# Attention with a gated recurrence on eight cores: the gates' input part made for two batches at once, tanh taken from SBUF

### What does this kernel compute?

```python
# B, L, H = 16, 512, 256; 16 heads of 16; x: [16, 512, 256]
def attn(x):
    q = heads(x @ Wq)
    k_s, v_s = heads of x @ Wkv_short;  k_l, v_l = heads of x @ Wkv_long
    decay_bias = -abs(pos[None, :] - pos[:, None]) * (1 - decay_factor)
    alpha = sigmoid(mix_weight)
    out = alpha * softmax(q @ k_s.T / 4 + decay_bias) @ v_s + (1 - alpha) * softmax(q @ k_l.T / 4) @ v_l
    return out.reshape(B, L, H) @ Wo

def ffn(x):                      # a recurrence over the 16 batches
    c = broadcast(in_c, (L, H))
    for xt in x:                 # xt: [512, 256]
        ft = sigmoid(xt @ wf.T + c @ uf.T + bf)
        it = sigmoid(xt @ wi.T + c @ ui.T + bi)
        gt = tanh(xt @ wc.T + c @ uc.T + bc)
        c = ft * c + it * gt
    return tanh(einsum("tbi,oi->tbo", x, wo) + c @ uo.T + bo)

x = layernorm(x + attn(x))
return layernorm(x + ffn(x))
```

### What does the change do?

The rows' part of the gates is made once for a group (`xf`: f and i together in 512 columns, `xg`: 256 columns; 128 rows for a pair), and VectorE adds the biases, now held in all 128 partitions, on its way to SBUF (`rows_part`). The bias matmul is gone. The state's part (`cf` 512 columns, `cg` 256) is made per batch; for the second batch of a pair 64 zero rows stand ahead of the state's, so that its result lies in the partitions of its rows part. VectorE adds it to `rows_part` into `gates`, and ScalarE takes tanh within SBUF in the next quarter, after which VectorE renews the state. For batch 15 the state's part goes to the scores' PSUM banks ahead of the last `wo`, and the rows' part is accumulated onto it ahead of the last `xo`.

```diff
@@ -19,7 +19,8 @@
 G3 = 3 * H
-GATE_COLS = {"f": slice(0, H), "i": slice(H, 2 * H), "g": slice(2 * H, G3)}
+GATE_COLS = {"xf": slice(0, 2 * H), "xg": slice(2 * H, G3), "cf": slice(0, 2 * H), "cg": slice(2 * H, G3)}
 SCALE = -0.25
...
@@ -49,45 +50,31 @@
         first[n].append(("k", n + 1))
-    for g in range(len(GROUPS) - 3):
-        at = 8 * g + 9
-        a, b = GROUPS[g]
-        second[at] += [("wo", g)]
-        second[at + 2] += [("xo", g)]
-        second[at + 5] += [("st", a)]
-        second[at + 8] += [("st", b)]
-    second[58] += [("xt", 6)]
-    second[59] += [("xo", 6)]
-    second[60] += [("st", 12)]
-    second[61] += [("wo", 7)]
-    second[62] += [("st", 13), ("xt", 7)]
-    second[63] += [("xo", 7)]
-    second[64] += [("st", 14)]
     for n in range(1, QUARTERS):
...
     for g in range(len(GROUPS) - 3):
-        second[8 * g + 10] += [("xt", g)]
-    for g in range(len(GROUPS) - 3):
         at = 8 * g + 9
         a, b = GROUPS[g]
-        for i, (kind, t) in enumerate((("f", a), ("i", a), ("g", a), ("f", b), ("i", b), ("g", b))):
-            second[at + 2 + i].append((kind, t))
-    for n in range(8, QUARTERS - 3, 8):
-        second[n + 1].sort(key=lambda task: task[0] == "wo")
+        second[at] += [("wo", g)]
+        second[at + 1] += [("xt", g)]
+        second[at + 2] += [("xf", g)]
+        second[at + 3] += [("cf", a)]
+        second[at + 4] += [("xg", g), ("cg", a)]
+        second[at + 5] += [("st", a), ("xo", g)]
+        second[at + 6] += [("cf", b)]
+        second[at + 7] += [("cg", b)]
+        second[at + 8] += [("st", b)]
     second[57] += [("wo", 6)]
-    second[58] += [("f", 12)]
-    first[59] += [("i", 12)]
-    second[59] += [("g", 12)]
-    second[60] += [("f", 13)]
-    first[61] += [("i", 13)]
-    second[61] += [("g", 13)]
-    second[62] += [("f", 14)]
-    first[63] += [("i", 14)]
-    second[63] += [("g", 14)]
-    second[65] += [("wo", 8), ("xt", 8), ("f", 15), ("i", 15), ("g", 15), ("xo", 8), ("st", 15), ("share", 0)]
+    second[58] += [("xt", 6)]
+    second[59] += [("xf", 6), ("xg", 6)]
+    second[60] += [("cf", 12), ("cg", 12)]
+    second[61] += [("st", 12), ("wo", 7), ("cf", 13), ("cg", 13)]
+    second[62] += [("xo", 6), ("st", 13), ("xt", 7)]
+    second[63] += [("xf", 7), ("xg", 7), ("cf", 14), ("cg", 14)]
+    second[64] += [("xo", 7), ("st", 14)]
+    second[65] += [("wo", 8), ("xt", 8), ("xo", 8)]
     return first, second
...
@@ -172,7 +159,8 @@
         state, keep, gain = sb("state", [NQ, H]), sb("keep", [NQ, H]), sb("gain", [NQ, H])
-        st_h, st_l = sb("st_h", [P, KC, NQ], F32R), sb("st_l", [P, KC, NQ], F32R)
+        st_h, st_l = sb("st_h", [P, KC, 2 * NQ], F32R), sb("st_l", [P, KC, 2 * NQ], F32R)
         end_h, end_l = sb("end_h", [P, KC, 2, NQ], F32R), sb("end_l", [P, KC, 2, NQ], F32R)
...
@@ -247,8 +235,7 @@
                 load_weight(n, w)
-            for row in (0, 32):
-                sp.dma_start(gates[row:row + 1, :], gate_bias.unsqueeze(0)).then_inc(small_in, 16)
+            sp.dma_start(gate_rows[:, :], gate_bias.unsqueeze(0).to_broadcast([P, G3])).then_inc(small_in, 16)
             sp.dma_start(state[:, :], in_c.unsqueeze(0).to_broadcast([NQ, H])).then_inc(small_in, 16)
...
@@ -272,8 +259,8 @@
             pool.memset(consts[:, 1:2], -0.5).then_inc(memsets, 1)
-            pool.memset(ones[:, :].bitcast(F32), 1.0).then_inc(memsets, 1)
-            pool.memset(bias_rows[:, :].bitcast(F32), 0.0).then_inc(memsets, 1)
+            pool.memset(st_h[:, :, 0:NQ].bitcast(F32), 0.0).then_inc(memsets, 1)
+            pool.memset(st_l[:, :, 0:NQ].bitcast(F32), 0.0).then_inc(memsets, 1)
...
@@ -386,15 +373,14 @@
                     act.activation(x1t_h[:, :, 0:n], src[:, 0:KC * n].rearrange("p (k n) -> p k n", k=KC), ACT.Copy).then_inc(x1t_hi, 1)
-                if kind in GATE_COLS:
-                    act.activation(gates[:, GATE_COLS[kind]], src[0:NQ, 0:H], ACT.Tanh).then_inc(done, 1)
                 if kind == "st":
                     value = src[:, 0:KC * NQ].rearrange("p (k q) -> p k q", k=KC)
-                    if arg < B - 1:
-                        act.activation(st_h[:, :, :], value, ACT.Copy).then_inc(st_hi, 1)
-                    else:
-                        for twice in range(2):
-                            act.activation(end_h[:, :, twice, :], value, ACT.Copy).then_inc(st_hi, 1)
+                    act.activation(st_h[:, :, NQ:2 * NQ], value, ACT.Copy).then_inc(st_hi, 1)
+            def open_gates(task):
+                emptied_after(act, task)
+                cols = GATE_COLS[task[0]]
+                act.activation(gates[:, cols], gates[:, cols], ACT.Tanh).then_inc(gates_on, 1)
...
@@ -426,6 +412,9 @@
                     exponent(4 * n + 1)
+                for task in SECOND[n - 1]:
+                    if task[0] in ("cf", "cg"):
+                        open_gates(task)
                 for task in FIRST[n]:
...
@@ -436,6 +425,13 @@
                     take(task)
+            for i, cols in enumerate((GATE_COLS["cf"], GATE_COLS["cg"])):
+                act.wait_ge(last_added, i + 1)
+                act.activation(gates[:, cols], gates[:, cols], ACT.Tanh).then_inc(gates_on, 1)
+            act.wait_ge(last_full, 3)
+            for twice in range(2):
+                act.activation(end_h[:, :, twice, :], scores_ps[2][:, 0:KC * NQ].rearrange("p (k q) -> p k q", k=KC), ACT.Copy).then_inc(st_hi, 1)
             for g in range(2 * len(GROUPS)):
...
@@ -486,25 +482,30 @@
                     dve.tensor_tensor(xo[0:n, arg, :], src[0:n, 0:H], bo_sb[0:n, :], ALU.add).then_inc(done, 1)
-                if kind == "f":
-                    emptied_after(dve, task)
-                    dve.scalar_tensor_tensor(keep[:, :], gates[:, 0:H], 1.0, state[:, :], ALU.add, ALU.mult).then_inc(gate_step, 1)
-                if kind == "g":
-                    emptied_after(dve, ("i", arg))
-                    emptied_after(dve, task)
-                    dve.scalar_tensor_tensor(gain[:, :], gates[:, H:2 * H], 1.0, gates[:, 2 * H:G3], ALU.add, ALU.mult).then_inc(gate_step, 1)
-                    dve.wait_ge(gate_step, 2 * arg + 2)
-                    dve.scalar_tensor_tensor(state[:, :], keep[:, :], 0.5, gain[:, :], ALU.mult, ALU.add).then_inc(s_done, 1)
+                if kind in ("xf", "xg"):
+                    n, cols = rows_of(arg), GATE_COLS[kind]
+                    dve.wait_ge(work_full, NUMBER[task] + 1)
+                    dve.tensor_tensor(rows_part[0:n, cols], src[0:n, 0:cols.stop - cols.start], gate_rows[0:n, cols], ALU.add).then_inc(done, 1)
+                if kind in ("cf", "cg"):
+                    group, i = group_of(arg)
+                    rows, cols = slice(NQ * i, NQ * i + NQ), GATE_COLS[kind]
+                    dve.wait_ge(work_full, NUMBER[task] + 1)
+                    emptied_after(dve, ("x" + kind[1], group))
+                    dve.tensor_tensor(gates[:, cols], src[rows, 0:cols.stop - cols.start], rows_part[rows, cols], ALU.add).then_inc(done, 1)
                 if kind == "st":
-                    value = src[:, 0:KC * NQ].rearrange("p (k q) -> p k q", k=KC)
-                    if arg < B - 1:
-                        dve.wait_ge(st_hi, arg + 1)
-                        low(st_l[:, :, :], value, st_h[:, :, :]).then_inc(done, 1)
-                    else:
-                        dve.wait_ge(st_hi, arg + 2)
-                        for twice in range(2):
-                            i = low(end_l[:, :, twice, :], value, end_h[:, :, twice, :])
-                        i.then_inc(done, 1)
+                    dve.wait_ge(st_hi, arg + 1)
+                    low(st_l[:, :, NQ:2 * NQ], src[:, 0:KC * NQ].rearrange("p (k q) -> p k q", k=KC), st_h[:, :, NQ:2 * NQ]).then_inc(done, 1)
+            def keep_state(t):
+                dve.wait_ge(gates_on, 2 * t + 1)
+                dve.scalar_tensor_tensor(keep[:, :], gates[:, 0:H], 1.0, state[:, :], ALU.add, ALU.mult).then_inc(gate_step, 1)
+            def renew_state(t):
+                dve.wait_ge(gates_on, 2 * t + 2)
+                dve.scalar_tensor_tensor(gain[:, :], gates[:, H:2 * H], 1.0, gates[:, 2 * H:G3], ALU.add, ALU.mult).then_inc(gate_step, 1)
+                dve.wait_ge(gate_step, 2 * t + 2)
+                dve.scalar_tensor_tensor(state[:, :], keep[:, :], 0.5, gain[:, :], ALU.mult, ALU.add).then_inc(s_done, 1)
...
@@ -526,16 +527,10 @@
                 if step == 0:
-                    dve.wait_ge(small_in, 5 * 16)
-                    dve.wait_ge(memsets, 4)
-                    for row in (0, 32):
-                        for cols, factor in ((slice(0, 2 * H), 0.5), (slice(2 * H, G3), 1.0)):
-                            dve.tensor_scalar(bias_rows[row:row + 1, cols], gates[row:row + 1, cols], factor, None, ALU.mult).then_inc(rows_set, 1)
+                    dve.wait_ge(small_in, 4 * 16)
+                    dve.tensor_scalar(gate_rows[:, 0:2 * H], gate_rows[:, 0:2 * H], 0.5, None, ALU.mult).then_inc(rows_set, 1)
```

(82 more changed lines are left out.)

### What did one profiled run look like?

The page is one execution under the profiler, slowest core; times in us unless marked ns, Lnnn a source line. Parts: engine busy times, 40 slices in busy tenths (PEclk is TensorE's granted clock), DMA queues, the critical chain, the costliest instruction groups (busy, mean ns, idle before and its releaser), DMA issues.

```text
span 607.8 us, 13712 instructions; the slowest of 8 cores (604.3 to 607.8 us)
## 1 busy us (share of the span) xinstructions
PE 560.9 (92%) x5164; PEld 417.0 (69%) x5164; DVE 402.3 (66%) x1046; ACT 330.2 (54%) x816; POOL 298.5 (49%) x429
## 2 busy tenths in 40 slices
PE   3898898999999999999999999999999999899860
PEld 2665566777777777777767777777767777777660
DVE  2668787766676657766677667766676667566525
ACT  3474566655566545665566555665555655546315
POOL 3446464644555454644555454744465454334204
PEclk9898999999999999999999999999999999999975
DMA  7800301010001001010101000010101000000002
GB/s 191 258 2 2 105 1 36 2 36 1 36 2 37 1 2 36 2 36 2 36 1 37 2 6 31 2 37 1 36 1 36 1 2 2 2 1 1 2 1 70
DMA packets 10468, 16.62 MB, mean 27 GB/s; under 512 B 1250, under 2 KB 4642, under 8 KB 10404
## 3 DMA queue, kind: packets, MB, share of 16 engines
q1 hardware_dynamic: 10404, 15.74, 8.5%
HBM read 14.69 MB, written 1.05 MB: 26 GB/s over the span
## 4 chain that ended last, share of the span: by engine, by line
PE 85%; DVE 7%; ACT 3%; issue 2%; DMA 2%; POOL 0%; SPq 0%; ACTq 0%; POOLq 0%; DVEq 0%
PE work L653 41%; PE work L739 21%; PE out_ps L756 11%; PE scores_ps L730 10%; ACT probs L405 2%; DMA raw<-in_wk 2%; PE work L706 1%; PE work L713 1%; DVE x L512 1%; PE work L691 1%; DVE vals L471 1%; DVE turned L567 1%; DVE stats L633 1%; DVE xo L620 0%; DVE bias_rows L533 0%
## 5 line engine op out<-in xcount | busy, mean ns | idle before, releaser
L295 POOL TENSOR_SCALAR probs<-probs,inverse,small 128x512 f32<-128x512 f32 x256 | 196.5, 772 | 243.8 <-DVE inverse L563 243.1
L739 PEld LDWEIGHTS work<-ident_sb,probs 128*128 128x128 f32 x1024 | 108.8, 141 | 65.9 <-issue 61.4
L739 PE MATMUL work<-ident_sb,probs 128*128 128x128 f32 x1024 | 144.2, 281 | 0.1
L410 ACT ACTIVATE turned<-work 128x512 f32<-128x512 f32 x128 | 76.6, 599 | 119.0 <-PE work L739 118.9
L567 DVE COPY turned<-work 128x512 f32<-128x512 f32 x128 | 87.9, 686 | 39.3 <-PE work L739 39.3
L556 DVE CUSTOM_DVE_ANT_0 probs<-scores_ps,dist_sb 128x512 f32<-128x512 f32 x128 | 85.3, 685 | 15.9 <-PE scores_ps L730 15.8
L405 ACT ACTIVATE probs<-probs,least 128x512 f32<-128x512 f32 x128 | 91.3, 715 | 2.5 <-DVE least L556 2.5
L559 DVE TENSOR_REDUCE least<-scores_ps 128x1 f32<-128x512 f32 x128 | 83.6, 674 | 12.6 <-PE scores_ps L730 12.6
L405 ACT ACTIVATE probs<-scores_ps,least 128x512 f32<-128x512 f32 x128 | 87.4, 688 | 7.0 <-DVE least L559 7.0
L390 ACT ACTIVATE gates<-work 64x256 f32<-64x256 f32 x48 | 18.2, 378 | 103.4 <-PE work L653 103.4
L730 PE MATMUL scores_ps<-keys,q_pairs 32*128 32x512 f32 x512 | 73.0, 640 | 0.7 <-ACT keys L385 0.7
(11 more groups left out here) (130 smaller groups left out, 798.4 us busy)
## 6 DMA issues: line engine op xcount, KB each, us to landing
x_in<-in_xT SPq DMA_DIRECT2D x16, 512.0 KB, 4.1
xq_in<-in_xq SPq DMA_DIRECT2D x2, 512.0 KB, 8.2
x<-in_x_own SPq DMA_DIRECT2D x1, 896.0 KB, 6.7
out<-xo SPq DMA_DIRECT2D x7, 128.0 KB, 1.7
x<-in_uc SPq DMA_DIRECT2D x1, 768.0 KB, 10.2
xo<-in_wx SPq DMA_DIRECT2D x1, 768.0 KB, 12.1
raw<-in_wk SPq DMA_DIRECT2D x1, 512.0 KB, 9.4
raw<-in_wv SPq DMA_DIRECT2D x1, 512.0 KB, 10.2
```

The source lines that it names most:

```text
L295: pool.tensor_scalar(probs[:, u % P_RING, :], probs[:, u % P_RING, :], inverse[:, u % 8:u % 8 + 1], share, ALU.mult, ALU.mult).then_inc(no ...
L410: act.activation(turned[:, u % T_RING, :, :].rearrange("p c n -> p (c n)"), bank_of(("turn", u)), ACT.Copy).then_inc(emptied[BANKS["turn", ...
L739: last = pe.transpose(dst[:, P * c:P * c + P], probs[:, u % P_RING, P * c:P * c + P], ident_sb[:, :])
```

### What were the times without the change?

| | before |
|---|---|
| median of three runs | 609.31 us |
| profiled execution, its own time | 609.55 us |
| its span on the slowest core (spans 604.3 to 607.8) | 607.8 us |
| TensorE busy | 560.9 us (92%), 5164 matmuls |
| VectorE busy | 402.3 us (66%) |
| ScalarE busy | 330.2 us (54%) |
| GpSimd busy | 298.5 us (49%) |
| chain that ended last | TensorE 85%, VectorE 7%, ScalarE 3% |

### Did it help?

The edit hardly moved the run time (-0.48%).

The changed kernel takes 606.73 us (median of five, 605.28 to 607.53) against 609.31 us. The ratio is 0.9952, with a 95% interval of 0.9939 to 0.9965: faster by half a per cent, where 3.3% was forecast.

The account below looks back on a forecast made before the run. TensorE was taken to bound the kernel where the change acts. 609.3 us less 20.3 of matmuls, less 2.5 at the end, plus 2.5 for new waits gave 589.0 us, range 585.0 to 596.0.

Parts of the forecast that it names:

- 20.3 of matmuls: Gates of seven pairs and batch 14: 20 us plus 0.35 of TensorE's matmuls go away, nearly all on the path.
- Which work goes away: Gates per pair of batches: rows' part made once, state's part twice, 9.2 us to 6.3, so 2.9 us less.
- I allow 2.5 us for new waits on banks and on state: Allowance added to the sum for new waits on banks and state: 2.5 us.
- strongest rival: VectorE's additions delay the softmax in some 45 quarters by 0.5 us each: 22.5 us, about 611; slower had chance 0.04.
- 3.3 us per pair: VectorE's additions of 64 and 128 rows replace bias matmuls: estimated 3.3 us per pair, which fits its slack.
- The end: Batch 15's gates, alone at half clock, some 7.4 us before: the end gains about 2.5 us.
- an idle 1.55 us: At the end, the state's part fills TensorE's 1.55 us wait and delays the output product by some 0.6 us.
- The price of the end before: Batch 15's gates at half clock: 12 matmuls in 2.56 us, some 7.4 us in all.

### Why was the prediction wrong?

The forecast was 589.0 us, 585.0 to 596.0; the kernel took 606.7, so 17.7 us are missing. In the medians of the eight cores they lie as follows. Between the starts of quarters 8 and 63, 5.6 us were gained where 17.8 were forecast (20.3 of matmuls less 2.5 of waits): 12.2 missing. At the end 6.4 us were lost where 2.5 were to be gained: 8.9 missing. At the start 3.8 us were gained that the forecast did not have.

**Which work goes away: right.** The forecast took 2.9 us of matmuls off each pair of batches (one product with 128 rows for two batches, no bias product), priced at 0.117 us per 256 columns. Once the state was renewed half a quarter earlier, with the same matmuls, a pair took 65.5 us against 68.0: 2.5 us. From quarter 8 to 62 that kernel gained 19.5 us over the one before, of which some 1.2 us are work that the new order put behind the last scores.

**The step that failed: "I allow 2.5 us for new waits on banks and on state".** This is the main cause of the missing gain. The change takes the gates in two steps: additions in the gates' quarter, tanh and renewal in the next. On VectorE the renewal stood behind that quarter's last reciprocal, which itself waits for the quarter's last exponential. The transpose of the new state kept its place in that same quarter. A result that had been ready 4.2 us, half a quarter, ahead of its use now came up to 1.0 us too late in each of twelve batches, and 3.1 and 2.6 us too late for batches 12 and 13, ahead of whose transposes nothing covers the wait. So TensorE waited 17.4 us for the state in the attention, where it had not waited at all, against the 2.5 us allowed for all new waits. Moving only the renewal half a quarter forward took the time from 606.7 to 592.45 us, 14.3 us less. Moving it to the same late place in the kernel before, with nothing else of the change, made that one slower by 49 us (there the transpose stands ahead of the values' product, so each wait is 2.4 us, and the granted clock fell behind most of them). The granted clock and the busy time of the kernel before gave no warning, as both are of engines and the loss was in one handover.

**Where the forecast looked for danger: wrong.** Its strongest rival was that VectorE's additions delay the softmax. They cost 3.3 us per pair as estimated (three times 0.69 for 64 or 128 rows by 512 columns and 0.42 for 256), VectorE's busy time in 66 us rose from 44.8 to 49.5, and with the state earlier it was 51.6 while TensorE was busy for 65.6. The forecast had 611 us for that rival, near the 606.7 measured, but by another cause: with the additions in place and only the renewal moved the time was 592.45 us. The slack was there; the order within it was not.

**The end: the sign was wrong.** Forecast was a gain of 2.5 us; the stretch from the last quarter's scores on became longer by 6.4 us (medians of eight cores, 43.6 to 50.0). The forecast had batch 15's part from the state fill an idle 1.55 us and delay the last output product by 0.6. In fact it had to wait for the state of batch 14 first and then took 2.31 us, and the output product began 4.1 us after the last weighing instead of 1.8, a delay of 2.3 us. TensorE stayed idle through the layernorm, and behind it the rows' part took 4.10 us at half clock (3.8 forecast). With the state's part made behind the output product instead, in the kernel with the state earlier, the delay was gone, the granted clock stayed at 1.00, the rows' part took 2.29 us and the stretch was 4.7 us shorter. The price of the end before was also taken from the slowest core: batch 15's gates took 7.4 us there (core 5), and 6.0 on core 0. Further, VectorE added the gates only behind its addition for the last `xo`: they were full by 564.2 us in the run with the state earlier, and the first addition began at 565.8. With the two additions put first (and the state earlier) the stretch was 2.0 us shorter. The two moves were not run together, so how far they overlap stays open. The new order also moved work behind the last scores (24 products of 4.2 us, for batch 14, in place of 26 of 256 columns, 3.0 us at 0.117 us each); that 1.2 us is read from the traces and was not tried.

**A gain that the forecast missed: 3.8 us at the start.** Before, VectorE split the bias into high and low parts on one partition at a time, and TensorE waited for the copy behind it; after, the bias needs one scaling on all 128 partitions. Before and after, core 0:

```profile
53.83 2.75 DVE L533 TENSOR_SCALAR bias_rows<-gates 1x512 fp32r<-1x512 f32 x4
...
57.36 0.50 PE L653 MATMUL work<-x_h,wk_h 128*128 128x512 f32 x1 [2.23 <-DVE vals L471]
```

```profile
53.99 0.83 DVE L531 TENSOR_SCALAR gate_rows<-gate_rows 128x512 f32<-128x512 f32 x1
```

Quarters 4 and 5 took 10.06 and 9.09 us before and 7.89 and 7.98 after; quarters 4 to 7 together 35.4 and 31.6 (medians of the cores). That the bias is the cause is read from the traces, and was not tried by itself. Without the 3.8 us the changed kernel would stand at some 610.5 us, above the one before.

### What carries over to other kernels?

When work of a value's chain is moved a stage later, write down for each value when it is ready and when it is used, and look at what stands ahead of its last step on its engine; "the engine has slack" says nothing on that. Here the repair was to move two calls by half a quarter, worth 14.3 us, over five times the 2.6 us that the change itself had brought. At the end of a kernel, where nothing overlaps, put products into the gaps behind the step that everybody waits for, not ahead of it: they then also keep the clock up.

### What did the hardware show?

The renewal of the state (64 x 256, both inputs in SBUF) took 0.42 us in all 16 cases before, core 0, where GpSimd was never at work as it began. After, core 0, it began while GpSimd was scaling probabilities in 14 of 16 cases (for one, GpSimd from 275.38 us for 0.86, the renewal from 275.63 us for 0.88) and took 0.71 to 0.88 us; in the other two it took 0.42. After, core 0, this line's tile (duration min/median/max), and before:

```profile
L508 DVE SCALAR_TENSOR_TENSOR state<-keep,gain x16: 416/876/877, 141.5 to 585.6; 64x256 f32<-64x256 f32 x16
```

```profile
L497 DVE SCALAR_TENSOR_TENSOR state<-keep,gain x16: 416/418/419, 139.6 to 586.0; 64x256 f32<-64x256 f32 x16
```

The Trainium skill's page "SBUF — State Buffer", section "Who interferes with whom", says that a VectorE instruction with two SBUF inputs and a GpSimd instruction that reads SBUF contend for one shared read interface, and that the order of issue decides which of the two blocks. The trace agrees: GpSimd's instruction had begun first, and the renewal ended 0.27 us after it in all 14 cases, whether it had 0.61, 0.53 or 0.45 us to go. The renewal stands in the chain that TensorE waited for, so up to 0.46 us of each wait is this.

In the kernel before with the late renewal, core 0, the granted clock fell to the level of 1.2 GHz behind 11 of the 14 waits of 2.4 to 2.7 us (for one, six products of 512 columns took 2.86 us instead of 1.39). Ahead of each of these waits TensorE had made eight transposes, and behind it two. In the middle of the changed kernel, where the waits were 1.0 us and products stand right before them, the clock stayed at 1.00. No run here tells the length of the wait from what stands around it. The Trainium skill's page "TensorE: Matmul & The Clock Gate", section "What's actually happening", puts it that "the default state is throttled, and activity releases the throttle". The traces agree: with products again behind the wait that ended at 298.75 us, the mean was 0.81 in 300 to 306 us and 1.00 in 306 to 312. In the changed kernel, core 0, the clock also fell behind the last wait of the attention (0.50 in 555 to 560 us, eight matmuls of the scores in 2.02 us instead of 1.07). Its last stretch was 3.4 us longer than with the state renewed earlier (52.3 against 48.9 us), but the medians of the eight cores differ by only 0.6 us.
